# New orders of the steps on all five engines of a fused conv and WKV kernel, and a split wait

### Which function is being tuned?

```python
x = x + conv_ref(gn(x), w3, w5, w7)            # x: 32 x 96 x 56 x 56, float32
x = x + wkv_ref(gn(x), Wk, Wv, Wr, Wo, ln_g, ln_b, w_decay, u)

# gn: group norm, 32 groups of 3 channels.
# conv_ref: depthwise convolution, 3x3 / 5x5 / 7x7 on 32 channels each.
# wkv_ref, with xs = pixels of an image as a sequence of T = 3136:
k, v, r = xs @ Wk.T, xs @ Wv.T, xs @ Wr.T
x_bi = 0.5 * (wkv_scan(k, v) + flip(wkv_scan(flip(k), flip(v))))   # decay and bonus per channel
h = sigmoid(r) * x_bi
h = layernorm(h, over channels) * ln_g + ln_b
out = h @ Wo.T
```

### Which lines change?

All five lists get a new order; the steps in them stay the same, and so does the engine that carries out each. Beside it, `receptance` 0 waits for the last key chunk alone and `receptance` 1 for the last value chunk alone, where both waited for both. The diff, cut to the start of each list (the rest of each is reordered in the same way):

```diff
 SP_ORDER = """
-    to.0.0 windows.1.2 to.0.2 windows.1.1 to.0.4 windows.1.0 to.0.6 to.0.8 to.0.10 pixels.2 windows.2.2 to.1.0-2
-    windows.2.1 to.1.3 windows.2.0 to.1.4-11 pixels.3 to.2.0-1 store.0.0 windows.3.2 store.0.1 to.2.2 windows.3.1
+    to.0.0 windows.1.2 windows.1.1 to.0.2 to.0.4 to.0.6 to.0.8 to.0.10 windows.1.0 pixels.2 to.1.0-3 windows.2.2
+    to.1.4-10 windows.2.1 to.1.11 windows.2.0 pixels.3 to.2.0 windows.3.2 windows.3.1 store.0.0 to.2.1 store.0.1
...
 ACT_ORDER = """
-    scale1.0 spread.0.0-1 scales.0 windows.0.0-3 spread.0.2 high.0.0 spread.0.3 windows.0.4 high.0.1 windows.0.5-6
-    to.0.1 high.0.2 windows.0.7 scale1.1 decays.0 windows.0.8-11 high.0.3 scales.1 to.0.3 high.0.4 windows.1.0-1
-    high.0.5 windows.1.2-3 high.1.0 to.0.5 high.1.1 windows.1.4-5 to.0.7 to.0.9 windows.1.6 to.0.11 scale2.0
-    windows.1.7 exp.0.0 biased.0.0 high.1.2 biased.0.1 exp.0.1 biased.0.2 exp.0.2 biased.0.3 exp.0.3 windows.1.8
+    spread.0.0-3 scale1.0 scales.0 windows.0.0-1 high.0.0 windows.0.2-6 high.0.1 windows.0.7 to.0.1 decays.0
+    high.0.2 windows.0.8 high.0.3 windows.0.9-10 to.0.3 scale1.1 high.0.4 windows.0.11 scales.1 to.0.5 windows.1.0
+    high.0.5 windows.1.1 to.0.7 high.1.0 to.0.9 windows.1.2-3 to.0.11 windows.1.4-5 high.1.1 windows.1.6 scale2.0
+    exp.0.0 biased.0.0 windows.1.7 exp.0.1 biased.0.1 exp.0.2 windows.1.8 biased.0.2 windows.1.9-10 biased.0.3
...
 POOL_ORDER = """
-    shift.0 mask.0.0-1 low.0.0 mask.0.2 low.0.1-2 shift.1 mask.0.3 low.0.3 mask.0.4-5 low.0.4 mask.1.0 low.0.5
+    shift.0 mask.0.0 low.0.0 mask.0.1 low.0.1 mask.0.2 low.0.2 mask.0.3-4 low.0.3 shift.1 low.0.4 mask.0.5 low.0.5
...
 PE_ORDER = """
-    mean1.0 negated.0 square1.0 scales.0 transposes.0 mean1.1 convolve.0.0-2 negated.1 convolve.0.3-4 square1.1
-    convolve.0.5-9 scales.1 convolve.0.10-15 convolve.1.0 parts.0.0-1 convolve.1.1 mean2.0 output.0 square2.0
-    convolve.1.2-3 bias.0 keys.0.0 values.0.0 convolve.1.4 values.0.1 keys.0.1 convolve.1.5 values.0.2 keys.0.2
-    convolve.1.6 values.0.3 keys.0.3 values.0.4 keys.0.4 convolve.1.7-8 values.0.5 keys.0.5 convolve.1.9
+    mean1.0 negated.0 square1.0 scales.0 convolve.0.0-3 mean1.1 transposes.0 convolve.0.4-6 negated.1
+    convolve.0.7-9 square1.1 convolve.0.10 scales.1 convolve.0.11-15 output.0 parts.0.0-1 convolve.1.0 mean2.0
+    convolve.1.1 square2.0 convolve.1.2 bias.0 keys.0.0 values.0.0 keys.0.1 values.0.1 keys.0.2 values.0.2
+    convolve.1.3 values.0.3 keys.0.3 values.0.4 convolve.1.4 keys.0.4 convolve.1.5-6 values.0.5 convolve.1.7
...
 DVE_ORDER = """
-    prepare.0.0-1 stats1.0.0-2 negate1.0 prepare.0.2 means1.0 split.0.0 spread.0.0-2 stats1.1.0 spread.0.3
-    stats1.1.1-2 split.0.1 spread.0.4 negate1.1 high.0.4 spread.0.5 high.0.5 means1.1 high.0.6 spread.0.6 add.0.0
-    spread.0.7 high.0.7 stats2.0.0 projections.0 add.0.1-2 stats2.0.1 add.0.3-4 stats2.0.2-4 place.0.0 add.0.5
-    stats2.0.5 place.0.1 aggregate.0 means2.0 norms2.0 output.0 weights2.0 add.1.0 stats2.1.0 bias.0 scan.0.0
+    prepare.0.0-2 split.0.0 stats1.0.0-2 negate1.0 spread.0.0 means1.0 spread.0.1-3 stats1.1.0-1 split.0.1
+    spread.0.4 high.0.4 spread.0.5 stats1.1.2 high.0.5 add.0.0 negate1.1 spread.0.6-7 high.0.6-7 means1.1
+    add.0.1-2 projections.0 stats2.0.0-2 add.0.3 stats2.0.3 place.0.0 add.0.4 stats2.0.4 add.0.5 stats2.0.5
+    place.0.1 aggregate.0 output.0 means2.0 norms2.0 weights2.0 bias.0 scan.0.0-1 add.1.0 sums.0.0 scan.0.2
...
             def receptance(n, o):
-                if o < 2:
+                if o == 0:
                     pe.wait_ge(s_ek, n.count(NCH, NCH))
+                elif o == 1:
                     pe.wait_ge(s_ev, n.count(NCH, NCH))
                 else:
                     pe.wait_ge(s_th, n.count(NCH, o - 1))
```

More of the change, by code:

```diff
@@ L220 @@
 SP_ORDER = """
-    to.0.0 windows.1.2 to.0.2 windows.1.1 to.0.4 windows.1.0 to.0.6 to.0.8 to.0.10 pixels.2 windows.2.2 to.1.0-2
-    windows.2.1 to.1.3 windows.2.0 to.1.4-11 pixels.3 to.2.0-1 store.0.0 windows.3.2 store.0.1 to.2.2 windows.3.1
-    to.2.3 store.0.2 windows.3.0 store.0.3 to.2.4-7 store.0.4 to.2.8-11 to.3.0 store.0.5-6 store.1.0 to.3.1-3
-    store.1.1 to.3.4 store.1.2 to.3.5 store.1.3-4 to.3.6-11 store.1.5-6 store.2.0-6 store.3.0-6
+    to.0.0 windows.1.2 windows.1.1 to.0.2 to.0.4 to.0.6 to.0.8 to.0.10 windows.1.0 pixels.2 to.1.0-3 windows.2.2
@@ L225 @@
+    to.1.4-10 windows.2.1 to.1.11 windows.2.0 pixels.3 to.2.0 windows.3.2 windows.3.1 store.0.0 to.2.1 store.0.1
+    to.2.2-5 store.0.2 to.2.6 store.0.3 to.2.7-10 store.0.4 to.2.11 windows.3.0 store.0.5-6 to.3.0 store.1.0
+    to.3.1 store.1.1-2 to.3.2 store.1.3 to.3.3-7 store.1.4 to.3.8-10 store.1.5 to.3.11 store.1.6 store.2.0-6
+    store.3.0-6
 """
 ACT_ORDER = """
-    scale1.0 spread.0.0-1 scales.0 windows.0.0-3 spread.0.2 high.0.0 spread.0.3 windows.0.4 high.0.1 windows.0.5-6
-    to.0.1 high.0.2 windows.0.7 scale1.1 decays.0 windows.0.8-11 high.0.3 scales.1 to.0.3 high.0.4 windows.1.0-1
@@ L229 @@
-    high.0.5 windows.1.2-3 high.1.0 to.0.5 high.1.1 windows.1.4-5 to.0.7 to.0.9 windows.1.6 to.0.11 scale2.0
-    windows.1.7 exp.0.0 biased.0.0 high.1.2 biased.0.1 exp.0.1 biased.0.2 exp.0.2 biased.0.3 exp.0.3 windows.1.8
-    high.1.3 exp.0.4 biased.0.4 windows.1.9-11 invert.0.0 high.1.4 biased.0.5 exp.0.5 biased.0.6 high.1.5 exp.0.6
-    invert.0.1 gates.0 gate.0.0-6 logs.0 invert.0.2-3 scale1.2 invert.0.4 scales.2 windows.2.0-1 invert.0.5
-    windows.2.2 invert.0.6 windows.2.3 scale2.1 high.2.0 invert.0.7 windows.2.4 square.0.0 invert.0.8 windows.2.5
@@ new lines @@
+    high.0.2 windows.0.8 high.0.3 windows.0.9-10 to.0.3 scale1.1 high.0.4 windows.0.11 scales.1 to.0.5 windows.1.0
+    high.0.5 windows.1.1 to.0.7 high.1.0 to.0.9 windows.1.2-3 to.0.11 windows.1.4-5 high.1.1 windows.1.6 scale2.0
+    exp.0.0 biased.0.0 windows.1.7 exp.0.1 biased.0.1 exp.0.2 windows.1.8 biased.0.2 windows.1.9-10 biased.0.3
+    exp.0.3 high.1.2 biased.0.4 invert.0.0 high.1.3 windows.1.11 exp.0.4 high.1.4 exp.0.5 biased.0.5 invert.0.1
+    exp.0.6 biased.0.6 high.1.5 gates.0 gate.0.0-6 logs.0 invert.0.2-3 scale1.2 scales.2 windows.2.0-2 invert.0.4
@@ new lines @@
+    high.2.0 invert.0.5-6 windows.2.3-4 scale2.1 invert.0.7-8 windows.2.5-6 square.0.0 windows.2.7 exp.1.0
+    high.2.1 windows.2.8-9 exp.1.1 deviation.0.0 high.2.2 invert.0.9 finish.0.0 square.0.1 high.2.3 exp.1.2
+    invert.0.10-11 deviation.0.1 exp.1.3 invert.0.12 windows.2.10 exp.1.4 square.0.2 windows.2.11 finish.0.1
+    scale1.3 deviation.0.2 high.2.4 invert.0.13 exp.1.5 scales.3 windows.3.0-1 exp.1.6 invert.1.0 high.2.5
+    square.0.3 windows.3.2 invert.1.1 deviation.0.3 finish.0.2 windows.3.3 high.3.0 invert.1.2 square.0.4
@@ new lines @@
+    windows.3.4 deviation.0.4 invert.1.3 windows.3.5 invert.1.4 windows.3.6 square.0.5 finish.0.3 deviation.0.5
+    invert.1.5-6 windows.3.7 finish.0.4 square.0.6 high.3.1-2 invert.1.7 deviation.0.6 invert.1.8 gates.1
+    gate.1.0-1 finish.0.5 gate.1.2-4 high.3.3 square.1.0 gate.1.5-6 logs.1 scale2.2 windows.3.8 invert.1.9
+    deviation.1.0 windows.3.9 invert.1.10 exp.2.0 invert.1.11 exp.2.1 square.1.1 exp.2.2 deviation.1.1 finish.0.6
+    exp.2.3 windows.3.10 invert.1.12 square.1.2 finish.1.0 invert.1.13 invert.2.0 deviation.1.2 exp.2.4
@@ new lines @@
+    windows.3.11 square.1.3 invert.2.1 exp.2.5 finish.1.1 deviation.1.3 high.3.4 invert.2.2 exp.2.6 invert.2.3
+    finish.1.2 high.3.5 square.1.4 deviation.1.4 invert.2.4 square.1.5 invert.2.5 finish.1.3 deviation.1.5
+    invert.2.6 square.1.6 finish.1.4 deviation.1.6 invert.2.7 gates.2 gate.2.0-3 finish.1.5 gate.2.4-6 logs.2
+    square.2.0 scale2.3 invert.2.8 finish.1.6 deviation.2.0 invert.2.9 exp.3.0 square.2.1 invert.2.10
+    deviation.2.1 exp.3.1 invert.2.11 finish.2.0 exp.3.2 square.2.2 invert.2.12 exp.3.3 deviation.2.2 invert.2.13
@@ new lines @@
+    square.2.3 exp.3.4 finish.2.1 deviation.2.3 exp.3.5 finish.2.2 square.2.4 invert.3.0-1 deviation.2.4 exp.3.6
+    invert.3.2 square.2.5 finish.2.3 deviation.2.5 invert.3.3-4 square.2.6 deviation.2.6 finish.2.4 invert.3.5
+    gates.3 gate.3.0-1 finish.2.5 gate.3.2-6 logs.3 invert.3.6-9 finish.2.6 square.3.0 invert.3.10 square.3.1
+    deviation.3.0 square.3.2 deviation.3.1 invert.3.11 deviation.3.2 finish.3.0 invert.3.12 square.3.3 finish.3.1
+    invert.3.13 deviation.3.3 square.3.4 finish.3.2 deviation.3.4 finish.3.3 square.3.5-6 deviation.3.5-6
@@ new lines @@
+    mask.1.0 low.1.0 mask.1.1-2 low.1.1 weigh.0.0-1 mask.1.3 weigh.0.2 low.1.2 weigh.0.3-4 mask.1.4 quotient.0.0
+    weigh.0.5 low.1.3 weigh.0.6 mask.1.5 low.1.4-5 quotient.0.1 shift.2 quotient.0.2-3 mask.2.0 quotient.0.4
+    low.2.0 quotient.0.5-7 gate.0.7 mask.2.1 quotient.0.8 low.2.1 mask.2.2 gate.0.8 mask.2.3 low.2.2
+    quotient.0.9-10 gate.0.9 quotient.0.11 gate.0.10 mask.2.4 low.2.3 shift.3 quotient.0.12 gate.0.11 mask.2.5
+    mask.3.0 low.2.4 quotient.0.13 quotient.1.0-1 low.2.5 quotient.1.2 gate.0.12-13 mask.3.1 quotient.1.3-4
@@ new lines @@
```

(74 more changed lines are left out.)

18 lines of the change are left out of this document (added).

### Where does the old version spend its time?

One profiled execution on the slowest core, in us unless ns is written; L12 is line 12 of the kernel. 1 busy time (PEld: TensorE's weight loads), 2 busy tenths in 40 slices (PEclk: granted clock), 3 DMA queues, 4 the chain that ended last, 5 costly groups with the idle time before them and its releaser, 6 DMA issues. The chain is left out here.

```text
span 331.0 us, 5032 instructions; the slowest of 8 cores (323.0 to 331.0 us)
## 1 busy us (share of the span) xinstructions
PE 274.9 (83%) x1540; PEld 159.5 (48%) x1540; DVE 285.3 (86%) x447; ACT 214.3 (65%) x401; POOL 164.8 (50%) x191
## 2 busy tenths in 40 slices
PE   0129995999966879999999999999898986929981
...
DVE  1698454399999989999999999999999999999962
ACT  1091751377793746769899866678587678685960
POOL 0032670447276576385876867546166965151200
PEclk9999998799985959999999999999999997587996
DMA  6940774613444001212640110221500010001121
GB/s 173 307 149 3 127 142 59 206 28 82 93 64 147 2 15 32 84 24 82 129 69 4 55 33 3 45 68 44 70 22 21 27 38 21 0 0 42 41 66 51
...
## 3 DMA queue, kind: packets, MB, share of 16 engines
...
## 5 line engine op out<-in xcount | busy, mean ns | idle before, releaser
L1315 DVE TENSOR_TENSOR_SCAN states<-decay_ps,states,terms 96x448 f32<-96x448 f32 x96 | 103.8, 1127 | 0.7 <-issue 0.2
L980 PE MATMUL conv_ps<-planes,wmat_hi 128*128 128x196 f16 x576 | 83.2, 259 | 0.1
L980 PE MATMUL conv_ps<-planes,wmat_lo 128*128 128x196 f16 x288 | 74.4, 258 | 0.0
L980 PEld LDWEIGHTS conv_ps<-planes,wmat_hi 128*128 128x128 f16 x576 | 55.5, 102 | 16.7 <-issue 15.8
L1325 DVE SCALAR_TENSOR_TENSOR states<-terms,eu,states 96x896 f32<-96x896 f32 x56 | 63.2, 1156 | 0.4
L864 POOL TENSOR_TENSOR states<-states 96x448 f32<-96x448 f32 x26 | 33.1, 1276 | 40.3 <-ACT states L752 40.3
L862 POOL TENSOR_TENSOR yfirst<-states 96x448 f32<-96x448 f32 x28 | 33.3, 1196 | 36.9 <-DVE states L1325 20.1
L986 PE MATMUL k_ps<-ring,wg 96*96 96x448 f32 x88 | 44.2, 586 | 4.5 <-DMA ring<-xpix 3.2
L986 PE MATMUL v_ps<-ring,wg 96*96 96x448 f32 x80 | 43.9, 633 | 0.6 <-DVE terms L1295 0.2
L843 POOL TENSOR_TENSOR planes<-xwin,planes 128x496 f16<-128x496 f32 (+2 forms) x24 | 26.5, 1109 | 19.8 <-ACT planes L717 19.8
L750 ACT ACTIVATE states<-states 96x448 f32<-96x448 f32 x56 | 31.7, 566 | 4.2 <-DVE states L1325 4.2
(11 more groups left out here) (140 smaller groups left out, 394.6 us busy)
## 6 DMA issues: line engine op xcount, KB each, us to landing
...
```

The lines of the kernel that those rows point to most:

```text
L980: last = pe.matmul(conv_ps[t % 2][:, side * PLANE:(side + 1) * PLANE], tap, view[:, bh:bh + BI, bw:bw + BJ], start=(at == 0), stop=(at == ...
L1315: dve.tensor_tensor_scan(state[:, buf(n, g), skip:size], aw.broadcast_to([C, size - skip]), pixels(term, n, g, 1, skip), first, ALU.mult, ...
```

### How fast was the old version?

| | |
|---|---|
| median of 3 runs | 331.02 us (329.36 to 331.67) |
| profiled execution, its own time | 332.76 us |
| its span on the slowest core (core 1) | 331.0 us |
| spans of the 8 cores | 323.0 to 331.0 us |
| granted TensorE clock, by core | 0.930 to 0.944 |
| busy: VectorE (DVE) | 285.3 us, 86% |
| busy: TensorE (PE) | 274.9 us, 83% |
| busy: ScalarE (ACT) | 214.3 us, 65% |
| busy: GpSimd (POOL) | 164.8 us, 50% |

### What happened to the run time?

Run time went up by 1.1%.

| | before | changed kernel |
|---|---|---|
| time, median | 330.69 us (329.36 to 331.67, 4 runs) | 334.55 us (333.77 to 335.91, 4 runs) |
| ratio | | 1.011, 95% interval 1.006 to 1.016: slower |
| profiled execution, slowest core | 331.0 us (core 1) | 334.1 us (core 2) |
| mean span of the 8 cores | 326.8 us | 329.8 us |

All ratios are of undisturbed runs; the profile of the experiment that moves `negated.2` alone is of a disturbed execution, from which only the waits and the clock at one place are read, and two of the three executions of the last experiment are disturbed and not compared.

The account below looks back on a forecast made before the run. VectorE was taken as the limit from the first scan on, so an order could only remove its idle time. The sum was 331.0 - 3 (convolution) - 2 (load) + 1 (late products), about 327; predicted 326.8 us, range 321.5 to 332.

Parts of the forecast that it names:

- VectorE is the limit from the first scan on: From 63.2 us on VectorE is busy 20.00 of 20 us in 140 to 160; work unchanged, only idle time removable.
- The convolution starts about 3.5 us and ends about 3 us earlier: Head: ScalarE multiplies high taps before `scale1.0`; scales at about 17.5, low part at 20.5 to 21; 3 us won.
- The load `windows.1.0` behind the ring transfers: Head: load now issued behind `to.0.10`, taking 1 to 3 us off the first keys product's 3.2 us ring wait.
- The head as a whole wins 5 us: Up to the first scan: 3 us from the convolution plus 2 from the load; scan at about 58, not 63.2.
- Behind the head the new orders give 1 us back: Behind the first scan: TensorE, busy 19.90 of 20 us, may deliver products late after an earlier head; costs 1 us.
- the rival: In the scans: the new order makes VectorE wait 7 us or more, about 333 us; slower had 0.11.
- The split receptance wait frees at most 1 us off the path: First receptance products: splitting their wait frees at most about 1 us off the path.
- The way to the other side: Scans: order tight for assumed durations makes VectorE wait for TensorE or ScalarE 7 us or more, about 333 us; slower 0.11.

Follow-up runs that it names:

- the last experiment: Kernel before with GpSimd's quotients (all but the first direction of image 0) and gates cut to one column each; 330.07 us in the profiled execution.

### Why was the prediction wrong?

It forecast 326.8 us, faster by over 1% with a chance of 0.55; the kernel took 334.55 us and is slower by 1.1%. The main cause is the new order behind the first scan: with the new head (the steps up to the first scan) kept and the old order and the old wait put back behind it, the ratio to the kernel before went from 1.011 to 0.990.

- **VectorE is the limit from the first scan on, so only its idle time can be won.** This held: it is busy 19.1 to 19.9 of 20 us in nearly every later stretch. But that its work is unchanged was taken to mean that its busy time is, and this grew from 285.3 to 287.3 us in the mean of the cores.
- **The convolution starts about 3.5 us and ends about 3 us earlier.** The mechanism was right, the size was off. On the slowest core the scales come at 17.67 us, against an expected 17.5, and the low part that lets TensorE start ends at 21.86 us (20.74 + 1.12), against 20.5 to 21 expected and 24.14 before; in the mean of the cores the convolution starts 2.7 us earlier. It ends only 1.5 us earlier, as it takes 23.2 instead of 22.0 us: two small steps of TensorE that stood ahead of it (`mean1.1` 0.43 us, `transposes.0` 0.37 us) now stand inside it; the other 0.4 us are not explained.
- **The load `windows.1.0` behind the ring transfers takes 1 to 3 us off the first keys product's wait.** The size was right: the wait for the ring is 1.5 us where it was 3.2 us (slowest cores; 0.4 and 2.0 us in the mean). That the place of this load did it was not tried alone.
- **The head as a whole wins 5 us (3 and 2), as the first scan starts at 58 instead of 63.2 us.** Direction right, size off: it starts 4.2 us earlier in the mean (on the slowest cores at 59.7 us), but with the new lists up to the first scan and the old ones behind it, the kernel took 329.2 us beside 332.0 us, a gain of 2.8 us. The sum took the earlier start for the gain; by the prediction's own rule only idle time counts, and of that 2.8 us went away (27.1 to 24.3 us), as some of VectorE's work only moved behind the first scan.
- **Behind the head the new orders give 1 us back.** This is the step that failed, and the one that turned the sign. The new lists behind the first scan, with the split wait that belongs to them, cost 2.1% with the new head (1.011 over 0.990), about 7 us, and 2.2% with the old one (340.0 us beside 332.0 us), 8 us. So the head wins 1.0% and the rest loses 2.1%. The sum priced this term only as late products behind an earlier head; new waits of a new order stood in the rival alone, and new collisions with GpSimd nowhere.
- **The split receptance wait frees at most 1 us off the path.** It was never measured alone. The new order of TensorE depends on it, as it puts `receptance.1.0` ahead of `values.1.6`, so it is part of the rest that loses. Whether it has a part in TensorE's thin stretch ahead of the half clock is open.
- **The way to the other side: VectorE waits for TensorE or ScalarE in the scans for 7 us or more, about 333 us.** The time came near, 334.55 us, and such waits are there, but they are about half of it: idle time behind the first scan grew by 3.4 us, not 7. The rest is 2.0 us of longer busy time, which no way of the prediction had, and a head that gave 2.8 us instead of 5.

What is shown of the rest's loss: a wait of 1.4 to 4.5 us by core (2.9 us in the mean) in VectorE's `means1.2`, a step of image 2's statistics that needs a small product of TensorE. 1.4 us of it, the wait of the two cores that keep the full clock, come from the product's place in the list; the rest goes with TensorE at half clock, to which it fell there on six of eight cores, behind a stretch in which it was busy 6.8 of 8 us as it waited 1.2 us for a gate. Moving the one awaited product forward only moved the wait to `add.1.4` (4.1 us). Filling TensorE's gap with a convolution part and moving that product forward removed the half-speed stretch on all eight cores, and VectorE's idle time there fell from 3.7 to 0.8 us; yet VectorE's last step ended only 1.3 us earlier (ratio 1.007 to before), mainly because `place.1.1`, another VectorE step, then fell beside GpSimd and took 1.54 instead of 0.38 us. With GpSimd's quotients and gates cut to one column, `sums.2.1` went from 2.19 to 1.14 us and `weights2.3` from 1.56 to 0.61 us, so that these steps were held up by GpSimd is shown as well. That this is what parts the two orders is not: the old orders, cut in the same way, gained nearly as much (3.1 against 3.4 us of busy time). The 1.2 us more of idle time from the first scan of image 3 on were not tried; 0.8 of them are waits on the six cores that run 3.4 us at half clock from 240 to 247 us.
